# Scaling each head's output projection as it is added to the residual, and splitting shared weights over three groups

**Profiler page.** The page is one execution under the profiler, slowest core; times in us unless marked ns, Lnnn a source line. Parts: engine busy times, 40 slices in busy tenths (PEclk is TensorE's granted clock), DMA queues, the critical chain, the costliest instruction groups (busy, mean ns, idle before and its releaser), DMA issues. The chain is left out here.

```text
span 274.8 us, 3855 instructions; the slowest of 8 cores (266.9 to 274.8 us)
## 1 busy us (share of the span) xinstructions
PE 244.2 (89%) x1194; PEld 190.6 (69%) x1194; DVE 205.5 (75%) x322; ACT 150.1 (55%) x414; POOL 164.0 (60%) x167
## 2 busy tenths in 40 slices
PE   7599859977997699898999999975999988999995
PEld 4378658865885488786888678843887656678883
DVE  2479999966979967987685866489564999766652
ACT  4168673666777637546558563750537578322320
POOL 1068979918999939518767994795536946110000
PEclk9779979999999959999999999996899999999999
DMA  6998152023000000009998040069990899200001
GB/s 164 168 347 220 63 139 93 0 101 131 1 0 0 2 0 0 2 24 272 195 224 281 2 153 0 2 102 162 209 197 0 129 150 197 44 0 0 2 2 38
DMA packets 8451, 26.22 MB, mean 95 GB/s; under 512 B 1392, under 2 KB 2032, under 8 KB 6768
## 3 DMA queue, kind: packets, MB, share of 16 engines
q0 software_dynamic: 1152, 9.44, 20.5%
q1 hardware_dynamic: 7280, 16.54, 20.1%
HBM read 35.15 MB, written 0.26 MB: 129 GB/s over the span
## 5 line engine op out<-in xcount | busy, mean ns | idle before, releaser
L1068 POOL TENSOR_TENSOR work<-work_plain,work 128x512 fp32r<-128x512 f32 x48 | 65.6, 1373 | 32.9 <-ACT work L914 29.3
L1202 DVE TENSOR_REDUCE mx<-banks 128x1 f32<-128x512 f32 (+1 forms) x48 | 31.6, 685 | 22.3 <-PE banks L531 22.2
L911 ACT ACTIVATE work_plain<-banks 128x512 f32<-128x512 f32 x48 | 28.8, 600 | 29.3 <-PE banks L559 29.3
L467 PE MATMUL banks<-work 128*128 128x512 f32 x108 | 31.9, 418 | 1.7 <-ACT work L786 1.7
L476 PE MATMUL banks<-work 128*128 128x512 f32 x108 | 30.1, 400 | 1.0 <-DVE work L1126 1.0
L473 PE MATMUL banks<-work 128*128 128x512 f32 x108 | 30.3, 400 | 0.0
L914 ACT ACTIVATE work<-banks 128x512 fp32r<-128x512 f32 x48 | 28.8, 599 | 0.0
L1264 DVE TENSOR_TENSOR banks<-banks,work_plain 128x512 f32<-128x512 f32 x35 | 24.1, 689 | 1.9 <-ACT work_plain L911 1.7
L467 PEld LDWEIGHTS banks<-work 128*128 128x128 f32 x108 | 20.8, 202 | 6.4 <-issue 2.1
L476 PEld LDWEIGHTS banks<-work 128*128 128x128 f32 x108 | 20.8, 193 | 6.0 <-DVE work L1126 1.4
L1169 DVE TENSOR_TENSOR work_plain<-work_plain 128x256 f32<-128x256 f32 x32 | 22.6, 746 | 2.4 <-ACT work_plain L847 1.6
(11 more groups left out here) (161 smaller groups left out, 551.0 us busy)
## 6 DMA issues: line engine op xcount, KB each, us to landing
kv<-in_wexp POOLq DMA_DIRECT2D x6, 1152.0 KB, 19.2
kv_plain<-in_wq SPq DMA_DIRECT2D x4, 1024.0 KB, 8.1
work_plain<-in_wo SPq DMA_DIRECT2D x4, 1024.0 KB, 10.8
work<-in_wexp POOLq DMA_DIRECT2D x2, 1152.0 KB, 23.3
q_plain<-in_ctxt SPq DMA_DIRECT2D x8, 256.0 KB, 4.2
work_plain<-in_sw SPq DMA_DIRECT2D x1, 1536.0 KB, 28.4
kv_plain<-in_wk SPq DMA_DIRECT2D x4, 256.0 KB, 4.9
kv_plain<-in_wv SPq DMA_DIRECT2D x4, 256.0 KB, 10.0
```

The costliest lines, as they stand in the source:

```text
L467: pe.matmul(ps, high[:, c], weights[:, 0, c], start=(c == 0), stop=False)
L911: act.activation(p[:, s % RING], ps_s[s % RING], ACT.Exp, scale=SCALE).then_inc(p_done, 1)
L1068: pool.tensor_tensor(pl[:, s % RING], p[:, s % RING], ph[:, s % RING].bitcast(F32), ALU.subtract)\
L1202: dve.tensor_reduce(mx[:, g % 2, heads[0]:heads[1], c:c + 1].rearrange("p h a -> p (h a)"), ps_m[max_bank(j)][:, 0:count * n].rearrange("p ...
```

**Old kernel.**

| | before |
|---|---|
| time, median of 3 runs | 276.09 us (275.58 to 276.15) |
| the profiled execution's time | 276.94 us |
| its span, slowest core (core 3) | 274.8 us |
| spans of the 8 cores | 266.9 to 274.8 us |
| TensorE busy | 244.2 us (89%) |
| VectorE busy | 205.5 us (75%) |
| GpSimd busy | 164.0 us (60%) |
| ScalarE busy | 150.1 us (55%) |

**Reference program.**

```
x = x + attention(layernorm(x), ctx, Wq, Wk, Wv, Wo, ...)
    # 16 heads, 4 key/value heads of 128 wide
    # probs = softmax(q k^T / sqrt(128)); out = (probs v) Wo^T
x = x + ffn(layernorm(x), ...)
    # shared = (silu(xt sw1^T) * (xt sw3^T)) sw2^T, in fp32
    # plus top 2 of 8 experts in bf16
```

**Patch.** The inverse sums are no longer spread to a full tile and multiplied into the output. The raw output is split instead, at steps 1 (high) and 4 (low) of the next group. The projection of each head has its own start and stop in PSUM, and VectorE multiplies it by the head's inverse sum as it adds it to the residual. One head is projected in each of the steps 5 to 8, and added two steps later. The splits of the output weights move from steps 1 to 4 to steps 2 to 5. Of the 11 pieces of the shared weights, 2 are split in group 1, 3 in group 2 and 6 in group 3.

```diff
+SW_AT = {(1, 10): (0,), (1, 11): (1,), (2, 9): (2,), (2, 10): (3,), (2, 11): (4,),
+         (3, 5): (5,), (3, 6): (6,), (3, 7): (7,), (3, 8): (8,), (3, 9): (9,), (3, 10): (10,)}
+WO_AT = 2
+OUT_AT = 5
...
-                def spread(g):
-
-                    pe.wait_ge(diag_done, g + 1)
-                    pe.matmul(ps_gr, ones[:, :], diag_inv, start=True, stop=True).then_inc(spread_mm, 1)
-
-                def project_out(g, heads=range(REP)):
+                def project_out(g, h):
 
                     pe.wait_ge(on_low_done, g + 1)
-                    pe.wait_ge(on_done, len(HALVES) * (g + 1))
-                    pe.wait_ge(wo_low_done, REP * (g + 1))
-                    for h in heads:
-                        cols = slice(h * P, (h + 1) * P)
-                        pe.matmul(ps_gr, on_high[:, cols], wo_split[:, 0, h], start=(h == 0), stop=False)
-                        pe.matmul(ps_gr, on_high[:, cols], wo_split[:, 1, h], start=False, stop=False)
-                        mm = pe.matmul(ps_gr, on_low[:, cols], wo_split[:, 0, h], start=False, stop=(h == REP - 1))
-                    if h == REP - 1:
-                        mm.then_inc(wo_mm, 1)
+                    pe.wait_ge(wo_low_done, REP * g + h + 1)
+                    pe.wait_ge(inv_done, g + 1)
+                    if g or h:
+                        pe.wait_ge(x_added, REP * g + h)
+                    cols = slice(h * P, (h + 1) * P)
+                    pe.matmul(ps_gr, on_high[:, cols], wo_split[:, 0, h], start=True, stop=False)
+                    pe.matmul(ps_gr, on_high[:, cols], wo_split[:, 1, h], start=False, stop=False)
+                    pe.matmul(ps_gr, on_low[:, cols], wo_split[:, 0, h], start=False, stop=True).then_inc(wo_mm, 1)
...
                         if kt == 1:
                             sums(g - 1)
-                        elif kt == 3:
-                            spread(g - 1)
-                        elif kt == 7:
-                            project_out(g - 1, range(REP if g < KVH - 1 else REP - 1))
+                        elif OUT_AT <= kt < OUT_AT + REP - (g == KVH - 1):
+                            project_out(g - 1, kt - OUT_AT)
...
-                    if g and kt == 5:
-                        act.wait_ge(on_done, len(HALVES) * g)
+                    if g and kt == 1:
+                        act.wait_ge(o_copied, g)
                         if g > 1:
-                            act.wait_ge(wo_mm, g - 1)
-                        copy(on_high, on).then_inc(on_high_done, 1)
+                            act.wait_ge(wo_mm, REP * (g - 1))
+                        copy(on_high, oraw).then_inc(on_high_done, 1)
...
-                    if 1 <= g < KVH - 1 and 1 <= kt <= REP:
+                    if 1 <= g < KVH - 1 and WO_AT <= kt < WO_AT + REP:
 
-                        out_weights_low(pool, g - 1, kt - 1)
+                        out_weights_low(pool, g - 1, kt - WO_AT)
...
+                def add_head(g, h):
+                    dve.wait_ge(wo_mm, REP * g + h + 1)
+                    dve.wait_ge(inv_done, g + 1)
+                    if g or h:
+                        dve.wait_ge(x_added, REP * g + h)
+                    dve.scalar_tensor_tensor(out=xres[:, :], in0=ps_gr, scalar=inv[:, g % 2, h:h + 1], in1=xres[:, :],
+                                             op0=ALU.mult, op1=ALU.add).then_inc(x_added, 1)
...
+                    if g and OUT_AT + 2 <= kt < OUT_AT + 2 + REP - (g == KVH - 1):
+                        add_head(g - 1, kt - OUT_AT - 2)
...
-                    if g and kt == 5:
+                    if g and kt == 4:
                         dve.wait_ge(on_high_done, g)
-                        dve.wait_ge(on_done, len(HALVES) * g)
-                        dve.tensor_tensor(on_low, on, on_high.bitcast(F32), ALU.subtract).then_inc(on_low_done, 1)
+                        if g > 1:
+                            dve.wait_ge(wo_mm, REP * (g - 1))
+                        dve.tensor_tensor(on_low, oraw, on_high.bitcast(F32), ALU.subtract).then_inc(on_low_done, 1)
...
                     if g and kt == 2:
                         dve.wait_ge(sums_mm, g)
-                        dve.reciprocal(inv[:, :], sums_of(ps_gr)).then_inc(inv_done, 1)
-                        dve.wait_ge(inv_done, g)
-                        diagonal(dve, diag_inv.rearrange("p (h k) -> p h k", h=REP), inv[:, :], REP)\
-                            .then_inc(diag_done, 1)
-                    if g and kt == 4:
-                        dve.wait_ge(spread_mm, g)
-                        dve.wait_ge(o_copied, g)
-                        if g > 1:
-                            dve.wait_ge(wo_mm, g - 1)
-                        for cols in HALVES:
-                            dve.tensor_tensor(on[:, cols], oraw[:, cols], ps_gr[:, cols], ALU.mult).then_inc(on_done, 1)
-                    if 0 < g < KVH - 1 and kt == 9:
-                        dve.wait_ge(wo_mm, g)
-                        if g > 1:
-                            dve.wait_ge(x_added, g - 1)
-                        dve.tensor_tensor(xres[:, :], xres[:, :], ps_gr, ALU.add).then_inc(x_added, 1)
+                        dve.reciprocal(inv[:, (g - 1) % 2], sums_of(ps_gr)).then_inc(inv_done, 1)
```

More of the change, by code:

```diff
@@ L70 @@
 KEEP_WARM_COPY = 2
-SW_PIECES, SW_STEPS = 2 * DC + NF, 6
+SW_PIECES = 2 * DC + NF
+SW_AT = {(1, 10): (0,), (1, 11): (1,), (2, 9): (2,), (2, 10): (3,), (2, 11): (4,),
+         (3, 5): (5,), (3, 6): (6,), (3, 7): (7,), (3, 8): (8,), (3, 9): (9,), (3, 10): (10,)}
+SW_AFTER = {n: -(-(n + 1) * FP // (2 * REP * P)) if n < 2 * DC else KVH - 1 for n in range(SW_PIECES)}
+assert [n for at in sorted(SW_AT) for n in SW_AT[at]] == list(range(SW_PIECES))
+assert all(g >= SW_AFTER[n] for (g, kt), pieces in SW_AT.items() for n in pieces)
+WO_AT = 2
+OUT_AT = 5
 HALVES = tuple(slice(j * D // 2, (j + 1) * D // 2) for j in range(2))
@@ L153, in build @@
         mtop = sb("mtop", [P, 2, REP])
-        inv = sb("inv", [P, REP])
+        inv = sb("inv", [P, 2, REP])
         score = sb("score", [P, E])
@@ L228, in build @@
         at += 512
-        on, on_low = part(at, 512), part(at, 512, F32R)
+        on_low = part(at, 512, F32R)
         at += 512
-        diag_inv = part(at, 512)
         at += 512
@@ L315, in build @@
         s_mm, p_done, ph_done, pl_done, pv_mm = sem("s_mm"), sem("p_done"), sem("ph_done"), sem("pl_done"), sem("pv_mm")
-        acc_done, sums_mm, inv_done, diag_done, spread_mm = (
-            sem("acc_done"), sem("sums_mm"), sem("inv_done"), sem("diag_done"), sem("spread_mm"))
+        acc_done, sums_mm, inv_done = sem("acc_done"), sem("sums_mm"), sem("inv_done")
         part_sums = sem("part_sums")
@@ L323, in build @@
         on_high_done, on_low_done = sem("on_high_done"), sem("on_low_done")
-        o_copied, on_done, wo_mm = sem("o_copied"), sem("on_done"), sem("wo_mm")
+        o_copied, wo_mm, out_mm = sem("o_copied"), sem("wo_mm"), sem("out_mm")
         x_added, xt_turned, xt_copied, gated, scored = (
@@ L358, in sw_piece @@
             return tuple(w[:, n - 2 * DC] for w in (sw2s, sw2_high, sw2_low))
-        def sw_pieces(kt):
-            step, per_step = kt - (KT - SW_STEPS), -(-SW_PIECES // SW_STEPS)
-            return range(step * per_step, min((step + 1) * per_step, SW_PIECES))
         def sums_of(ps):
@@ L581, in sums @@
                     if 0 < g < KVH - 1:
-                        pe.wait_ge(x_added, g)
+                        pe.wait_ge(x_added, REP * g)
                     for h in range(REP):
@@ L626, in project_out_last @@
                         pe.matmul(banks[:, ps, 0:cols.stop - cols.start], oraw[:, h * P:(h + 1) * P],
-                                  wos[:, g % 2, h, cols], start=True, stop=True).then_inc(wo_mm, 1)
+                                  wos[:, g % 2, h, cols], start=True, stop=True).then_inc(out_mm, 1)
                 def idle(ps, count):
@@ L678, in _ @@
                             sums(g - 1)
-                        elif kt == 3:
-                            spread(g - 1)
-                        elif kt == 7:
-                            project_out(g - 1, range(REP if g < KVH - 1 else REP - 1))
-                project_out(KVH - 2, (REP - 1,))
+                        elif OUT_AT <= kt < OUT_AT + REP - (g == KVH - 1):
+                            project_out(g - 1, kt - OUT_AT)
+                project_out(KVH - 2, REP - 1)
                 project_out_last()
@@ L914, in _ @@
                     act.activation(ph[:, s % RING], ps_s[s % RING], ACT.Exp, scale=SCALE).then_inc(ph_done, 1)
-                    if g and 1 <= kt <= REP:
+                    if g and WO_AT <= kt < WO_AT + REP:
+                        h = kt - WO_AT
                         act.wait_ge(wo_loaded[(g - 1) % 2], 16 * ((g - 1) // 2 + 1))
@@ L920, in _ @@
                         else:
-                            act.wait_ge(wo_mm, g - 1)
[L922 to L926, removed]
```

(56 more changed lines are left out.)

**Outcome.** The kernel now needs 0.94% more time.

The kernel became slower. The time is 278.43 us (median of 7 runs, 277.44 to 279.82) against 276.15 us before (7 runs on the same chip), a ratio of 1.0094 with a 95% interval of 1.0066 to 1.0121.

The account below looks back on a forecast made before the run. Groups 1 and 2 were taken as otherwise close to TensorE's bound, group 3 as VectorE-full until TensorE takes over. Gains of 5.8 + 1.8 + 2.5 less 1.5 gave 8.6 us, so 267.5 us, range 262.5 to 273.0.

Parts of the forecast that it names:

- Each head waits for the addition of the head before: Projections in groups 1 to 3: waiting for VectorE's addition costs perhaps 0.5 us a group, taking back 1.5 us.
- Removing the diagonal of inverse sums: Group 2: without VectorE's 7.17 us operation, the group falls to the length of group 1, 5.8 us less.
- Removing the spread of the inverse sums to a full tile: TensorE passes in each group: put at 0.9 us each, so groups 1 and 2 gain about 1.8 us together.
- Relieving VectorE in group 3: Group 3: about 7 us leaves full VectorE, three additions of about 0.7 us enter; 2.5 us counted, TensorE then bounds.
- The way to a slower time that was named: Step 4, groups 1 and 2: raw output's low part held 7 us each, about 279 us; slower overall had chance 0.08.

**Why the prediction was wrong.**

The kernel got 0.94% slower (276.15 to 278.43 us) because of one new wait. The attention steps run in groups of twelve, and groups 1 to 3 each project the heads of the group before. All heads of a projection pass through one PSUM bank, each one has to be added to the residual before the next may start, and in groups 1 and 2 the addition of the first two heads stands behind two reductions and a running sum in VectorE's program. TensorE waited 9.7 us for these additions in groups 1 to 3 and then ran part of the time at the 1.2 GHz level (granted clock 0.50). With each addition written one step after its projection instead of two, ahead of that step's reductions, and nothing else changed, the kernel took 268.04 us instead of 278.43, and TensorE's wait fell to 2.0 us. Measured against the kernel before, the ratios are 0.972 and 1.0094, so the position of the additions is worth 3.7%, about 10.3 us.

Point by point:

- **Each head waits for the addition of the head before; this was put at 0.5 us a group, 1.5 us in all. This is the step that failed.** It cost 5.2 us in each of groups 1 and 2 (31.8 against 26.6 us) and 1.5 us in group 3 (28.3 against 26.8), 11.9 us when these medians are summed. The 0.5 us had no working behind it. It had to be worked out along VectorE's program order: the reductions in front of the addition wait for matmuls that TensorE issues one step after the projection, so the addition, in this order, could not come earlier however idle VectorE was. VectorE stood idle for 1.79 us ahead of these reductions. The first head's projection started its last matmul at 158.77, and its addition of 0.74 us started only at 162.16, behind the reductions at 160.36 and the running sum at 161.56. That VectorE's queue is a strict FIFO is stated by the Trainium skill, "PSUM — Partial Sum Buffer", section "Engine vs sequencer instructions". The trace agrees, with the starts just given. The lower clock behind a wait was not counted in this term either, although it had been read, at 0.54, behind the gap in the kernel before; in group 1 it came to 1.6 us of the 5.2 us.
- **Removing the diagonal of inverse sums, which had held VectorE for 7.17 us, gives 5.8 us in group 2.** The mechanism is right and the size somewhat large. With this diagonal made by ScalarE instead of VectorE in the kernel before, and nothing else changed, group 2 fell by 4.3 us, from 32.7 to 28.4 us. The 5.8 us was the difference of two groups in the slowest core (33.7 less 27.9 us); in the median core it is 4.8 us (32.7 less 27.9 us). With the whole change and the additions one step earlier, groups 1 and 2 took 26.6 us each, so all of that difference is gone. In the kernel after, the new waits of group 2 have eaten most of this gain.
- **Removing the spread of the inverse sums to a full tile gives 0.9 us of TensorE in each of groups 1 and 2.** Not shown by itself; what was measured is consistent with it: with the additions one step earlier group 1, which had no long hold, went from 27.9 to 26.6 us. That 1.3 us holds the spread and all else that moved in the group; the spread by itself was not run.
- **Relieving VectorE in group 3 gives 2.5 us, and TensorE then takes over as the bound.** In the kernel before, with only the splits of the shared weights spread over groups 1 to 3, group 3 fell by 2.3 us (27.6 to 25.3 us). Together with the scaled additions this was not seen: group 3 took 28.3 us with the additions as in the change, 26.8 us one step earlier. So TensorE did not take over there. In the kernel after, it waited 3.6 us at once for the first head's addition, at 226.31, while VectorE worked without a gap from 220 to 228. Group 3 has no reductions of the next group, so here the addition stood behind other work of a full VectorE. Which of VectorE's operations in that run (the low part held for 3.03 us, the pieces, the low parts of the output weights) matters most was not tried.
- **The way to a slower time that was named, a hold of the low part of the raw output by GpSimd for 7 us, with about 279 us.** The time of 278.43 us came near it by coincidence, as the cause is another. The operation took 1.6 us in groups 1 and 2 and 3.0 us in group 3, and just the same in the kernel that took 268.04 us.

Without the 1.5 us for the additions the sum would have been 266.0 us; the kernel with the additions one step earlier took 268.04 us. The other terms add up to 10.1 us, and in that kernel the three groups together were 8.2 us shorter than before, with one wait of 2.0 us left in group 3. So the other terms held roughly as a sum, and the sign turned on this one wait.

**What to carry to other kernels.**

When an accumulation over several pieces in one PSUM bank is cut into separate pieces that another engine has to drain, each piece makes a round trip, and it must be costed along the draining engine's program order: look for anything in front of the drain that itself waits for the producer. Here the round trip cost TensorE no listed wait in groups 1 and 2 once the drain stood ahead of the operations that wait for TensorE's next step, and the fix was one position in the program. A predicted gap on TensorE may cost more than its length: behind waits of 1.80 us (group 1) and 3.59 us (group 3) of the kernel after, the granted clock fell to 0.50 and to 0.54, and in group 1 eight matmuls at the lower clock cost 1.6 us more. Behind the wait of 1.47 us in group 1 it stayed at 1.00.

**What the hardware showed that was not expected.**

A VectorE operation with all operands in SBUF took 7.17 us beside a busy GpSimd, far over the length of one GpSimd instruction. That GpSimd held it is read from the timing of the rows; no run took GpSimd's work away. GpSimd's timeline in the kernel before, while this operation lasted, from 181.29 to 188.46 us:

```profile
180.50 1.28 POOL L1068 TENSOR_TENSOR work<-work_plain,work 128x512 fp32r<-128x512 f32 x1
181.73 1.29 POOL L351 TENSOR_TENSOR kv<-work_plain,kv 128x512 fp32r<-128x512 f32 x1
182.97 1.28 POOL L1068 TENSOR_TENSOR work<-work_plain,work 128x512 fp32r<-128x512 f32 x1
184.21 1.26 POOL L351 TENSOR_TENSOR kv<-work_plain,kv 128x512 fp32r<-128x512 f32 x1
185.43 1.25 POOL L1068 TENSOR_TENSOR work<-work_plain,work 128x512 fp32r<-128x512 f32 x1
186.65 1.25 POOL L351 TENSOR_TENSOR kv<-work_plain,kv 128x512 fp32r<-128x512 f32 x1
187.87 1.71 POOL L1068 TENSOR_TENSOR work<-work_plain,work 128x512 fp32r<-128x512 f32 x1
```

By these rows VectorE got in only during the seventh instruction, which took 1.71 us instead of about 1.27 us. Every core showed one such operation of about 7.2 us in group 2. The same operation took 0.69 us in group 1 of that core, also beside a GpSimd without a gap; there it started 0.07 us before the next GpSimd instruction, which was the longer one:

```profile
153.39 0.69 DVE L344 TENSOR_TENSOR work_plain<-idt,inv 128x512 f32<-128x512 f32 x1
153.46 1.76 POOL L1068 TENSOR_TENSOR work<-work_plain,work 128x512 fp32r<-128x512 f32 x1
```

The Trainium skill, "SBUF — State Buffer", section "SBUF: two separate sides", says that the port pair shared by VectorE and GpSimd is an exclusive lock for the whole instruction and that the other one fully blocks. The 0.69 us beside the longer GpSimd instruction agrees with this, and the low parts of the raw output, which took 1.6 us in groups 1 and 2 of the kernel after beside GpSimd instructions of 1.3 us, fit a wait for one instruction. The 7.17 us does not fit a wait for one: by its rows VectorE was passed over several times. What settles whether it gets in after one instruction or after six was not found.
